# Attention values with the queries on the partitions and a column of ones per head

**Profile.** One profiled execution on the slowest core, in us unless ns is written; L12 is line 12 of the kernel. 1 busy time (PEld: TensorE's weight loads), 2 busy tenths in 40 slices (PEclk: granted clock), 3 DMA queues, 4 the chain that ended last, 5 costly groups with the idle time before them and its releaser, 6 DMA issues.

```text
span 143.1 us, 5710 instructions; the slowest of 8 cores (141.5 to 143.1 us)
## 1 busy us (share of the span) xinstructions
PE 129.2 (90%) x2514; PEld 91.9 (64%) x2514; DVE 101.4 (71%) x225; ACT 72.3 (51%) x157; POOL 41.6 (29%) x50
## 2 busy tenths in 40 slices
PE   5989989999898998999999899999799999999910
PEld 5975747786687984542468567666488567667300
DVE  5777996989687697497597647773667681747963
ACT  4077888986856055433354076657003713399001
POOL 1067999776759200092000000000000000453000
PEclk9999999999999999999999999999999999999995
DMA  4899700000000000000000000000000120514302
GB/s 132 197 282 194 246 1 5 0 5 7 2 5 0 5 0 0 5 0 5 0 0 5 0 5 0 7 5 5 0 5 0 32 50 5 34 10 32 17 0 73
DMA packets 3861, 4.90 MB, mean 34 GB/s; under 512 B 1340, under 2 KB 2812, under 8 KB 3836
## 3 DMA queue, kind: packets, MB, share of 16 engines
q1 hardware_dynamic: 3836, 4.53, 15.0%
HBM read 3.75 MB, written 0.26 MB: 28 GB/s over the span
## 4 chain that ended last, share of the span: by engine, by line
PE 75%; DVE 13%; ACT 4%; issue 4%; POOL 2%; DVEq 0%
PE pair L1509 14%; PE pair L950 10%; PE pair L172 9%; PE pair L1170 5%; PE pair L671 4%; PE pair L681 4%; PE pair L1147 3%; PE pair L724 3%; PE pair L702 3%; PE pair L1138 2%; PE pair L706 2%; PE pair L1525 2%; PE pair L1183 2%; PE pair L941 2%; PE pair L984 2%
## 5 line engine op out<-in xcount | busy, mean ns | idle before, releaser
L1287 POOL TENSOR_TENSOR straight<-column,part_cols 128x512 f32<-128x512 f32 x2 | 2.6, 1278 | 59.2 <-DVE column L1349 57.7
L379 POOL TENSOR_TENSOR X<-X,mx 128x1024 f32<-128x1024 f32 (+1 forms) x10 | 15.6, 1560 | 4.5 <-DVE mx L474 4.5
L950 PE MATMUL pair<-xs,w1s 96*32 96x256 f32 (+1 forms) x216 | 15.9, 451 | 0.3 <-DVE xs L837 0.3
L172 PE MATMUL pair<-ident 128*128 128x128 f32 x118 | 15.4, 282 | 0.0
L172 PEld LDWEIGHTS pair<-ident 128*128 128x128 f32 x118 | 13.9, 192 | 1.0 <-issue 0.8
L1108 ACT ACTIVATE z<-pair,bias 128x138 f32<-128x138 f32 x32 | 9.4, 377 | 6.9 <-PE pair L1147 6.9
L950 PEld LDWEIGHTS pair<-xs,w1s 96*32 96x32 f32 x216 | 7.0, 110 | 9.2 <-issue 5.4
L1509 PE MATMUL pair<-held_yd,w 32*32 32x512 f32 x128 | 11.6, 601 | 0.0
L593 ACT ACTIVATE PT<-pair 128x512 f32<-128x512 f32 x16 | 8.8, 595 | 5.3 <-PE pair L681 5.3
L1069 DVE COPY g<-pair 74x512 f32<-74x512 f32 x8 | 5.5, 687 | 7.8 <-PE pair L1175 7.8
L166 ACT ACTIVATE root<-mv,eps 128x1 f32<-128x1 f32 x4 | 1.2, 295 | 19.2 <-DVE mv L151 19.2
(11 more groups left out here) (190 smaller groups left out, 307.6 us busy)
## 6 DMA issues: line engine op xcount, KB each, us to landing
w3p<-in_w3p SPq DMA_DIRECT2D x1, 544.0 KB
w3m<-in_w3m SPq DMA_DIRECT2D x1, 544.0 KB
xw<-in_xw SPq DMA_DIRECT2D x2, 256.0 KB, 3.4
x<-in_x SPq DMA_DIRECT2D x1, 512.0 KB, 6.6
masks<-in_masks SPq DMA_DIRECT2D x1, 384.0 KB, 5.5
own<-x SPq DMA_DIRECT2D x8, 32.0 KB, 2.1
own_mask<-head_sig SPq DMA_DIRECT2D x8, 32.0 KB, 3.4
out<-y SPq DMA_DIRECT2D x2, 128.0 KB, 1.8
```

The source lines that it names most:

```text
L172: nc.tensor.matmul(bank[:, 0:P], operand, operand, start=True, stop=True)
L379: nc.gpsimd.tensor_tensor(groups(X[j % DEEP], w), groups(X[j % DEEP], w), spread_out(mx[j % DEEP], w), ALU.subtract)\
L950: last = nc.tensor.matmul(acc[half][g][C * b:C * b + C, columns], wts[:, 3 * g + row, :], xs[:, b, rows.start + row:rows.stop + row, :].re ...
```

**Old kernel.**

- median of 3 runs: 143.69 us (143.63 to 143.77)
- the profiled execution, its time: 144.87 us
- the profiled execution, its span (slowest core): 143.1 us
- TensorE busy: 129.2 us, 90%
- VectorE busy: 101.4 us, 71%
- ScalarE busy: 72.3 us, 51%
- GpSimd busy: 41.6 us, 29%
- share of TensorE in the chain that ended last: 75%
- granted TensorE clock, in each stretch of the first 60 us: 1.00

**Computes.**

```python
def _L0_conv_ref(x, qkv_w, proj_w, proj_b, bias_table):
    ...
    attn = jnp.einsum('wnqd,wnkd->wnqk', q, k) * SCALE
    ...
    attn = attn + bias[None]
    ...
    attn = jax.nn.softmax(attn, axis=-1).reshape(B * nW, NH, N, N)
    out = jnp.einsum('wnqk,wnkd->wnqd', attn, v)
    ...
    out = jnp.einsum('bchw,oc->bohw', out, proj_w) + proj_b[None, :, None, None]
    out = jnp.roll(out, (SHIFT, SHIFT), axis=(2, 3))
    return out
...
x = x + _L0_conv_ref(_gn(x), L0_conv_qkv_w, L0_conv_proj_w, L0_conv_proj_b, L0_conv_bias_table)
```

**Change tried.** The values' matmul has the turned exponentials as its stationary operand, in slices of 32 queries, and the values as its moving one: 2 heads of 8 channels, each with a column of ones behind it (18 columns). Queries so lie on the partitions of the result, and each head's sum beside its values. VectorE takes 16 reciprocals per partition and pair and multiplies, for all pairs, at its step j for pair j-2. The result of a pair is turned back by TensorE, copied by ScalarE, and projected in 32x32 tiles. The copy of the sums by ScalarE and the multiplication by GpSimd are gone. Zeroing of the value tiles moves from VectorE to GpSimd, and the zeroing of the next layer's padding is earlier on GpSimd. Row 0 is projected once at the end in place of in two parts. The projection weights shrink from two arrays of 128x256 to one of 128x32.

```diff
-            if j >= 3:
-                divide(j - 3, None, j - 2)
+            if j >= 2:
+                divide(j - 2)
...
-            for g in range(4):
-                part = slice(C * g, C * g + C)
-                nc.tensor.matmul(sums[part, 0, :], Vm[r][:, first + w, part], PT[j % 2][w][:, g, :], start=True, stop=True)
-            for b in range(2):
-                for g in range(4):
-                    part = slice(C * g, C * g + C)
-                    last = nc.tensor.matmul(sums[part, 1, 0:TOK], same_head[:, b, :], PT[j % 2][w][:, g, TOK * b:TOK * b + TOK],
-                                            start=b == 0, stop=b == 1)
+            after(pe, s["normed"], j)
+            pe.wait_ge(s["t_copied"], 2 * j + w + 1)
+            sums = sums_of(j, w)[:, w].rearrange("p g e -> p (g e)")
+            for g in range(4):
+                for b in range(2):
+                    for at in (TOK * b, TOK * b + TOK // 2):
+                        part = slice(at, at + TOK // 2)
+                        last = nc.tensor.matmul(sums[part, 2 * (HD + 1) * g:2 * (HD + 1) * (g + 1)], PT[j % 2][w][:, g, part],
+                                                Vm[r][:, first + w, 2 * g + b, :, :].rearrange("p i e -> p (i e)"), start=True, stop=True)
+            last.then_inc(s["pv_done"], 1)
...
+        def divide(j, w=None):
+
+            windows = slice(0, 2) if w is None else slice(w, w + 1)
+            dve.wait_ge(s["pv_done"], 2 * j + windows.stop)
...
+            nc.vector.reciprocal(inverse.rearrange("p w (g o) -> p w g o", o=1), sums[:, :, :, HD:HD + 1]).then_inc(s["inv_ready"], 1)
...
+            nc.vector.tensor_tensor(dst, sums[:, :, :, 0:HD], spread, ALU.mult).then_inc(s["normed"], 1)
...
+        def turn_back(j):
...
+            nc.tensor.transpose(V[:, P * slot:P * (slot + 1)], On[:, j, :], ident[:, :]).then_inc(s["back"], 1)
...
-            if j == 4:
-                project_out(0, 0, 2)
-            if j == LAST - 1:
-                project_out(0, 1, 4)
             if j > 0:
                 for w in range(2):
                     values(j - 1, w)
+            if j >= 3:
+                turn_back(j - 3)
...
         transposes(LAST, 0)
         for w in range(2):
             values(LAST - 1, w)
+        turn_back(4)
+        project_out(0, range(0, 4), range(2), 1)
         values(LAST, 0)
         transposes(LAST, 1)
-        project_out(1, 0, LAST - 1)
+        turn_back(5)
+        turn_back(6)
         values(LAST, 1)
-        project_out(1, 1, LAST + 1)
-        project_out(1, 2, LAST + 2)
-        keep_warm(nc, flat[0], ident[:, :], 7)
+        project_out(1, range(0, KEPT), range(2), 2)
+        for w in range(2):
+            turn_back_half(w)
+        for w in range(2):
+            project_out(1, range(KEPT, KEPT + 1), range(w, w + 1), 3 + w)
+        keep_warm(nc, V, ident[:, :], 7)
```

More of the change, by code:

```diff
@@ L172, in keep_warm, with prepare_pad @@
         nc.tensor.matmul(bank[:, 0:P], operand, operand, start=True, stop=True)
-def prepare(nc, pool, keep):
+def prepare_pad(nc, pool, keep):
     done = keep["prepared"]
@@ L179, in prepare @@
     nc.gpsimd.memset(keep["magic"][:, :], MAGIC).then_inc(done, 1)
+def prepare(nc, pool, keep):
+    done = keep["prepared"]
     pool.wait_ge(keep["loaded"], 16 * len(keep["loads"]))
@@ L209, in attention_layer @@
     wv = mem.sb("wv", [P, P])
-    wp, wpn = (mem.sb(n, [P, 2, P]) for n in ("wp", "wpn"))
+    wp = mem.sb("wp", [P, C])
     head_mask = keep["head_mask"]
@@ L219, in attention_layer @@
     RK = [mem.sb(f"RK{u}", [P, NW, NH, TOK]) for u in range(NROW)]
-    Vm = [mem.sb(f"Vm{u}", [P, NW, P]) for u in range(NROW)]
-    same_head = mem.sb("same_head", [P, 2, C])
+    Vm = [mem.sb(f"Vm{u}", [P, NW, NQ * 2, 2, HD + 1]) for u in range(NROW)]
     X, mx = ([mem.sb(f"{n}{i}", [P, *size]) for i in range(DEEP)] for n, size in (("X", (2, CH)), ("mx", (4 * NH,))))
     PT = [[mem.sb(f"PT{i}{w}", [P, 4, P]) for w in range(2)] for i in range(2)]
-    inv = [mem.sb(f"inv{i}", [P, 2, TOK]) for i in range(2)]
-    On = mem.sb("On", [P, NW, 2, TOK])
-    raw = [mem.sb(f"raw{i}", [P, 2, P + TOK]) for i in range(2)]
+    inv = [mem.sb(f"inv{i}", [P, 2, 2 * NH]) for i in range(2)]
+    On = mem.sb("On", [P, NPAIR, P])
+    OT = [mem.sb(f"OT{r}", [P, NW // 2, P]) for r in range(NROW)]
     S = pairs[0:2]
@@ L233, in attention_layer @@
     names = ("warm_set w_loaded bias_loaded masks_loaded v_loaded wp_loaded ones_set channel_sums channel_ready id_ready masks_set bn0 one_set "
-             "v_zero heads_zero heads_set r_dve r_act r_pool k_done q_done q_copied k_copied k_spread k_act k_pool table_ready v_done v_act q_row "
-             "s_done added mx_ready d_pool o_copied normed_pool e_ready t_done t_copied pv_done inv_ready normed proj_done out_copied x_pool x_added bn_next").split()
+             "v_zero v_ones r_dve r_act r_pool k_done q_done q_copied k_copied k_spread k_act k_pool table_ready v_done v_act q_row "
+             "s_done added mx_ready d_pool e_ready t_done t_copied pv_done inv_ready normed back back_copied proj_done out_copied x_pool x_added bn_next").split()
     s = {n: mem.sem(n) for n in names}
@@ L243, in attention_layer @@
     KEY_BANKS, QUERY_BANKS = (flat[0], O[:, :], flat[0]), (flat[1], V[:, :], flat[1])
[L244 to L247, removed]
+    SUMS = 2 * 2 * NH * (HD + 1)
+    KEPT = NW // 2 - 1
     VALUE_PIECES = [(odd, i) for odd in range(2) for i in range(2)]
@@ L250, in attention_layer, with out_bank @@
     LAST = NPAIR - 1
[L252 to L265, removed]
+    def out_bank(r, half):
+        return S[half if r else 1], CH // 2 * half
@@ new lines, in last_columns, with columns_of, rows_of @@
+    def last_columns(half, w):
+        return ((O, flat[1]), (flat[0], S[1][:, 1, :]))[w][half][:, 0:TOK // 2]
+    def columns_of(r, half, pairs, w):
+        if r and pairs.start == NW // 2 - 1:
+            return last_columns(half, w)
+        size, (whole, first) = TOK >> r, out_bank(r, half)
+        return whole[:, w, first + size * pairs.start:first + size * pairs.stop]
+    def rows_of(r, half):
+        first = SHIFT if r == 0 else (RQ - SHIFT, 0)[half]
+        return x[:, first:first + (WS >> r), :]
@@ L266, in residual_pieces, with copied_out, sbuf_pieces @@
+    def copied_out(r, half):
+        size = TOK >> r
+        return R[r][:, :, :].rearrange("p w q -> p (w q)")[:, NW * size * half:NW * size * (half + 1)]
+    def sbuf_pieces(r, half, windows):
+        rows, out = rows_of(r, half), copied_out(r, half).rearrange("p (w y x) -> p w y x", w=NW, x=WS)
+        last = min(windows.stop, NW - 1)
+        pieces = [(rows[:, :, SHIFT + WS * windows.start:SHIFT + WS * last].rearrange("p y (w x) -> p w y x", x=WS), out[:, windows.start:last])]
         if windows.stop == NW:
-            pieces += [(rows[:, :, W - SHIFT:W], out[:, NW - 1, :, 0:WS - SHIFT]),
-                       (rows[:, :, 0:SHIFT], out[:, NW - 1, :, WS - SHIFT:WS])]
@@ L269, in residual_pieces, with kept_piece @@
-        return pieces
+            pieces += [(rows[:, :, W - SHIFT:W], out[:, NW - 1, :, 0:WS - SHIFT]), (rows[:, :, 0:SHIFT], out[:, NW - 1, :, WS - SHIFT:WS])]
+        return pieces
+    def kept_piece(w):
+        rows, (whole, first) = rows_of(1, 0), out_bank(1, 0)
+        tokens = whole[:, w, first:first + TOK // 2 * KEPT].rearrange("p (j y x) -> p j y x", j=KEPT, x=WS)
+        at = SHIFT + WS * w
+        return rows[:, :, at:at + 2 * WS * KEPT].rearrange("p y (j v x) -> p j y v x", j=KEPT, v=2)[:, :, :, 0, :], tokens
@@ L271, in groups, with last_pieces @@
+    def last_pieces(half, w):
+        rows, tokens = rows_of(1, half), last_columns(half, w).rearrange("p (y x) -> p y x", x=WS)
+        if w == 0:
+            return [(rows[:, :, W - SHIFT - WS:W - SHIFT], tokens)]
+        return [(rows[:, :, W - SHIFT:W], tokens[:, :, 0:WS - SHIFT]), (rows[:, :, 0:SHIFT], tokens[:, :, WS - SHIFT:WS])]
     def groups(a, w=None):
@@ L294, in pieces_through, with part_of @@
         return j + 2 if w is None else (j > 0) * (j + 1) + 1 + w if j in (0, LAST) else j + 2
[L296 to L303, removed]
     def sums_of(j, w):
-        return sums_bank(j, w)[:, 2 * P * w:2 * P * (w + 1)].rearrange("p (k q) -> p k q", k=2)
+        bank = flat[0] if (j, w) == (LAST, 1) else O
+        return bank[:, 0:SUMS].rearrange("p (w g e) -> p w g e", w=2, e=HD + 1)
+    def part_of(j, w):
+        return j if j < LAST or w == 0 else j + 1
     def keys_for(bank, r, windows, h):
@@ L316, in value_piece @@
     def value_piece(r, odd, i):
-        dst = Vm[r][TOK * i:TOK * i + TOK, odd:NW:2, :].rearrange("p w (c i d) -> p w c i d", i=2, d=HD)[:, :, :, i, :]
+        dst = Vm[r][TOK * i:TOK * i + TOK, odd:NW:2, :, i, 0:HD]
         src = VALUE_BANKS[r][TOK * odd:TOK * odd + TOK, :].rearrange("p (w c i d) -> p w c i d", w=NW // 2, i=2, d=HD)[:, :, :, i, :]
@@ L353, in _ @@
         sp.dma_start(masks[:, :, :], d["masks"]).then_inc(s["masks_loaded"], 16)
```

(163 more changed lines are left out.)

**After the run.** Run time went up by 1.8%.

The changed kernel takes 146.81 us (median of 4 runs, 146.37 to 146.96) against 143.73 us (4 runs) for the kernel before; the ratio is 1.0177, with a 95% interval of 1.0139 to 1.0216, which is about 2.5 us. It is slower. The medians themselves lie 3.1 us apart; one of the four runs of the kernel before took 144.84 us. The profiled core's span is 145.0 us against 143.1.

The account below looks back on a forecast made before the run. TensorE was taken to bound most of the attention before; the change adds a turn in which VectorE's bias waits for values. 2.0 - 0.86 - 0.5 makes 0.6 us slower: 144.3 us, range 142.3 to 145.8.

Parts of the forecast that it names:

- The turn through four engines: Attention loop: pair j+1's bias waits for pair j-2's values; two pairs take 7.9 us, pair 6's transposes start 2.0 us late.
- the second projection gives back 0.86: Attention stretch on TensorE, behind pair 6's transposes: removing row 0's second projection there saves 0.86 us.
- The price of the values: Values' matmul on TensorE: 32 passes of 18 columns per window cost 0.44 us or less, as before.
- the strongest way to the other side: Values and tail: 18-column passes at half price take 0.4 us per pair off TensorE, tail gains 2 us; 142.7 us.
- The tail: End of attention: gains about 1 us by small tiles and short reciprocals, pays about 0.5 for turning back and copying.

**Why the direction was right and the size was wrong.**

The forecast was 144.3 us, 0.6 us slower; the change came out 2.5 us slower, at 146.81 us, outside the range of 142.3 to 145.8 us that was given.

The main cause of the measured outcome is the place of the quotient in VectorE's list. The change divides pair j-2 at step j, where it had been pair j-3, and in front of the next pair's bias. VectorE works through its list in order, so the bias of pair j+1 waits until TensorE has finished the values of pair j-2, which it does just before it needs pair j+1 itself to be under way. With the changed kernel's quotient put one step later, and nothing else touched, the kernel took 141.86 us, a ratio of 0.9836 to the kernel before, against 1.0177 with the quotient early: the order costs 1.0177 / 0.9836 = 1.035, about 5 us, and the rest of the change brings 1.6%, about 2.4 us. With that wait alone added to the kernel before, none of the new arithmetic in it, it took 150.31 us against 144.16.

Point by point:

- **The turn through four engines** was foreseen, and rightly sized up to pair 6. Its terms were 1.24 us for the bias, 1.26 for the maximum, 1.95 for the subtraction, 1.06 for the exponentials and 0.45 for the quotient. The trace has 1.22, 1.23, 1.91 and 1.06, and 0.50 from the reciprocal's start to the bias (the reciprocal took 0.26, where under 0.2 was estimated). Forecast starts of the transposes: 31.5 us for pair 4 and 39.4 for pair 6; measured, 31.77 and 39.70. That the turn of two pairs came out at 7.93 us for a forecast of 7.9 is in part luck: its values took 0.2 us less than the 0.9 in the sum, and hand-offs between the engines, which the sum did not have, took as much. In the first turn pair 4's exponentials also started 0.35 us after their subtraction had ended, behind ScalarE's copies.
- **The step that failed** is the one behind it: "the second projection gives back 0.86". The sum stopped the turn at pair 6 and then took a saved piece of TensorE's work off the end. The two projections of row 0, at 31.61 and 38.32 us before, stand behind the transposes of pairs 4 and 6 (the forecast had both behind pair 6's), and the second is the one that was taken off. But TensorE was not what bounded that stretch: the second window of pair 7 has its bias behind pair 5's quotient, so the turn goes around once more, and work saved on TensorE beside it shortens nothing. From pair 6's transposes to those of pair 7's second window the kernel before took 42.65 - 37.39 = 5.26 us with the projection in it. The changed one took 46.11 - 39.70 = 6.41 us on the profiled core and 5.58 us on one whose clock stayed up. Nothing was given back, and 0.3 to 1.2 us were added. The turn is not the only bound there: with the quotient one step later, where it does not bind, the same stretch took 5.1 to 5.4 us, TensorE waiting for other things, so the 0.86 us were not to be had in that order either. The loss at pair 7 stood at 46.11 - 42.65 = 3.46 us, where the sum had 2.0 - 0.86 = 1.14. The 2.3 us between them are 0.3 at pair 6, the 0.86 that was not given back, 0.3 for the longer stretch and 0.8 for the clock.
- **The clock** was left out of the sum. On the profiled core the granted clock fell to 0.77 and 0.81 in the stretches 38 to 46 us, after a wait of 1.57 us, and pair 6's transposes took 1.61 us instead of 1.09. It cost that core 6.41 - 5.58 = 0.83 us. That is a consequence of the waits and the smaller part: with both longest waits filled by matmuls of which nothing is read, the profiled execution kept 1.00 on all cores and took 145.92 us, and the median of four runs was 146.50 us, 1.0163 of the kernel before. By these the clock's share is 0.3 to 0.9 us of the loss. The Trainium skill, "TensorE: Matmul & The Clock Gate", Part 1, says that the clock's gate follows how busy the array has lately been; the trace agrees, 0.77 after the wait and 1.00 with the wait filled, though six of the eight cores kept 1.00 after the same wait.
- **The price of the values** was taken as unchanged at 0.44 us per window or less. It fell: the 64 passes of a pair take 0.67 us, where the 48 passes before took 1.02. This was the strongest way to the other side as the forecast named it, and it came true nearly in full, 0.35 us per pair of the 0.4 named. It did not make the kernel faster than before: the values are one leg of the turn, and with the cheaper leg in it pair 6's transposes still started 7.93 us after pair 4's, against 37.39 - 30.68 = 6.71 us before, with a projection in it. With the quotient late it does pay: TensorE's step is 2.97 us against 3.07 for the step from 26.66 to 29.73 us in the kernel before, although a turn-back of 0.26 us has been added to it.
- **The tail** was forecast to gain 0.5 us. From the transposes of pair 7's second window to the next layer's statistics matmul the kernel before took 48.81 - 42.65 = 6.16 us, the changed one 51.49 - 46.11 = 5.38 us, a gain of 0.8. The sign held, and the size was near.

Put together on the profiled cores: 3.5 us late at pair 7 less 0.8 in the tail is 2.7 us, beside 2.5 to 3.1 us by the times. These are the slowest cores of the two profiles, and the changed kernel's is one that lost clock; as the median of the eight cores the next layer's statistics matmul starts 50.8 - 48.7 = 2.1 us later.

**What to carry to other kernels.**

When work changes hands between engines, ask first where it stands in the list of the engine that takes it, and what the item behind it then waits for: a reciprocal that is four times as short can cost more than it saves if it stands one step early. When a sum says that a stretch is bound by a turn through several engines, follow that turn to its last item, and take nothing off for work saved on an engine that waits in it. Moving one line in the order is a cheap experiment, and it parts the cost of the order from the cost of the arithmetic.

**What the runs showed of the hardware that was not expected.**

Small passes in column tiles (each writes 32 of the result's 128 partitions) start very close together. The values of one pair in the changed kernel, as the timeline of TensorE has them, and those behind them:

```profile
24.55 0.74 PE L704 MATMUL pair<-Vm,PT 128*32 128x18 f32 x64
25.22 1.16 PE L650 MATMUL pair<-wv,R 128*128 128x128 f32 x8
```

That is 64 passes in 25.22 - 24.55 = 0.67 us, 10.5 ns from one to the next, each with a weight load of 32 columns of its own, in rotation over four column tiles. Passes of 64 columns in the same tiles went at 0.22 / 16 = 13.8 ns in the kernel before: 18 columns in place of 64 save a quarter of the price and not three quarters. The Trainium skill, "TensorE: Matmul & The Clock Gate", Part 1, "Wait — 56ns, not 53.3ns?", gives a floor of about 25 ns from start to start however few the columns are. The 10.5 ns here is under it, and for these tiled passes the measurement decides. What sets the 10.5 ns was not tried.
